# A transformer layer with attention by convolution and eight experts: logits by column groups, fp32 rows split after the gather, adds behind scatters

## The diff under test

- Logits: the 32 weight columns become the operand held in the array, and 128 tokens of each of the four batches stream past them, into partitions 32b to 32b+31 of one bank. They come out in the layout that the softmax needs. For the routing, ScalarE copies each half to SBUF and TensorE turns it back (8 transposes, in place of the 8 transposes of z_turn).
- Normalisation: two blocks of each group on ScalarE, two on GpSimd. GpSimd makes no halves any more; the table keeps fp32 rows (1,056 bytes with the gates, as before).
- Halves: made after the gather, per tile: the high one by ScalarE, the low one by VectorE, in a single buffer from which the transposing DMA reads. Tiles 0 and 1 are turned by TensorE instead (4 transposes each) and split on the way out of PSUM.
- The gather for tile n + 3 is issued in tile n (before: n + 2), and waits for the low half of tile n + 2 (before: for the transposing DMA of tile n).
- The adding DMA of projected rows comes behind the scatters of its tile, not ahead of them; y waits only for the scatters of the tile before. The waits for the landing of the last tiles' scatters are put at the ends of the nested branches, behind the inner ones.
- The first copy of x to the output is issued after the second group's normalisation and the others after every second group; before, all four behind the last load of x.

```diff
-ROW = 2 * D + 2 * NE
+ROW = D + NE
...
-                sp.wait_ge(hl_done, B * (g + 1))
-                k = B * (g % (NJ // 2))
-                sp.dma_start(xn_g[g, :, :, 0:2 * D], xh[2 * g // NJ][:, k:k + B].rearrange("p t l d -> p t (l d)").bitcast(U16)).then_inc(xn_out, 16)
-            sp.dma_start(xn_dram[TOK:TOK + PADROWS, :], zeros.bitcast(U16)).then_inc(pads_out, 16)
+                sp.wait_ge(xn_done, 2 * (g + 1))
+                sp.wait_ge(xnp_done, 2 * (g + 1))
+                sp.dma_start(xn_g[g, :, :, 0:D], xw[:, B * g:B * (g + 1), :]).then_inc(xn_out, 16)
...
             def x_turn(n):
 
-                sp.wait_ge(g_in[n % 2], 32 * (n // 2) + 32)
-                if n > 1:
-                    sp.wait_ge(g1_done, 4 * (n - 1))
+                sp.wait_ge(xlo_done, n + 1)
+                sp.wait_ge(g1_done, 4 * (n - 1))
                 for m in range(2):
                     sp.dma_start(xT[:, n % 2, :, :, m * P:(m + 1) * P].rearrange("p l k n -> p (l k) n"),
-                                 xs[:, n % 2, m, 0:2 * D].bitcast(BF16), transpose=True).then_inc(xT_in[n % 2], 16)
+                                 xh[:, m].rearrange("p l d -> p (l d)"), transpose=True).then_inc(xT_in[n % 2], 16)
...
-            x_turn(0)
...
-            def halves(t):
-
-                half = xh[2 * t // NT][:, t % (NT // 2)]
-                pool.wait_ge(xn_done, t + 1)
-                nc.gpsimd.tensor_copy(half[:, 0, :], xw[:, t, :]).then_inc(hl_hi, 1)
-                pool.wait_ge(hl_hi, t + 1)
-                nc.gpsimd.tensor_tensor(half[:, 1, :], xw[:, t, :], half[:, 0, :],
-                                        ALU.subtract).then_inc(hl_done, 1)
-
-            for t in range(NT):
-                halves(t)
-                if t in (3 * B - 1, 4 * B - 1):
-
-                    pool.wait_ge(x_in[NJ - 1], 16)
-                    for q in range(2 * (t // B) - 4, 2 * (t // B) - 2):
-                        nc.gpsimd.dma_start(out_b[q], x_cp[q]).then_inc(x_out, 16)
+            def norm(t):
+                nc.gpsimd.tensor_scalar(xw[:, t, :], xw[:, t, :], rstd[:, t:t + 1], nmr[:, t:t + 1], ALU.mult,
+                                        ALU.add).then_inc(xnp_done, 1)
+
+            for g in range(NJ):
+                pool.wait_ge(coef_done, g + 1)
+                for t in range(B * g + 2, B * (g + 1)):
+                    norm(t)
+                if g % 2 == 1:
+
+                    pool.wait_ge(x_in[g], 16)
+                    nc.gpsimd.dma_start(out_b[g // 2], x_cp[g // 2]).then_inc(x_out, 16)
...
+            def next_rows(n):
+
+                if n == 2:
+                    pool.wait_ge(gate_done, 1)
+                    pool.wait_ge(xtp_done, 1)
+                else:
+                    pool.wait_ge(gate_done, n)
+                    pool.wait_ge(xlo_done, n)
+                gather(n)
 
             def tile(n, convs, projs):
-                ahead = acc_before(n)
-                if n + 2 < NTILE:
-                    pool.wait_ge(gate_done, n + 1)
-                    pool.wait_ge(xT_in[n % 2], 32 * (n // 2) + 32)
-                    gather(n + 2)
-                if projs and projs[-1][1] % 2 == 1:
-                    add_rows(*projs[-1], ahead)
-                    ahead = ahead + 1
+                if n + 3 < NTILE:
+                    next_rows(n + 3)
                 for m in range(2):
 
                     pool.wait_ge(y_done, 2 * n + m + 1)
                     if n == 0:
                         pool.wait_ge(x_out, 16 * B)
                     if m == 0 and n > 0:
-                        pool.wait_ge(acc_out, 16 * ahead)
+                        pool.wait_ge(acc_out, 16 * acc_before(n))
                     nc.gpsimd.indirect_dma_start(
                         out=out[:, :], out_offset=bass.IndirectOffsetOnAxis(
                             ap=idt[:, 2 * n + m:2 * n + m + 1], axis=0),
                         in_=y[:, m, :], in_offset=None, compute_op=ALU.add,
                     ).then_inc(acc_out, 16)
-                if n >= MAYBE - 1:
-                    pool.wait_ge(acc_out, 16 * acc_before(n + 1))
-
-            def add_rows(b, j, ahead):
+                if projs and projs[-1][1] % 2 == 1:
+                    add_rows(n, *projs[-1])
...
+            def landed(n):
+
+                pool.wait_ge(acc_out, 16 * acc_before(n + 1))
+                if n + 3 < NTILE:
+                    pool.wait_ge(g_in, 32 * (n + 3))
+
+            def add_rows(n, b, j):
 
                 pool.wait_ge(at_done, NJ * b + j + 1)
-                pool.wait_ge(acc_out, 16 * ahead)
+                pool.wait_ge(acc_out, 16 * (acc_before(n) + 2))
...
+            next_rows(2)
+            for_tiles(pool, tile, landed)
...
+            def logits_out(h):
+
+                a.wait_ge(lg_done, NJ // 2 * (h + 1))
+                nc.scalar.activation(ez[:, h * S // 2:(h + 1) * S // 2], psz[:, h, :], ACT.Copy).then_inc(lgT_done, 1)
...
+            def x_hi(n):
+
+                if n < 2:
+                    a.wait_ge(xtp_done, n + 1)
+                    nc.scalar.activation(xT[:, n, 0].rearrange("p k n -> p (k n)"), ps_x[:, :],
+                                         ACT.Copy).then_inc(xhi_done, 1)
+                else:
+                    rows_wait(a, n)
+                    if n > 2:
+                        a.wait_ge(xT_in[(n - 1) % 2], 32 * ((n - 1) // 2))
+                    nc.scalar.activation(xh[:, :, 0, :], xs[:, :, 0:D], ACT.Copy).then_inc(xhi_done, 1)
...
-                for t in range(B * g, B * (g + 1)):
+                for t in range(B * g, B * g + 2):
                     norm(t)
                 if g + 1 < NJ:
                     std_of(g + 1)
                 if g >= 1:
                     turned_in(2 * g - 2)
                     turned_in(2 * g - 1)
-                if g == 6:
-
-                    a.wait_ge(lg_done, NT // 2)
+                if g == 5:
+                    logits_out(0)
+                if g == 7:
+
+                    a.wait_ge(lgt_done, 1)
                     nc.scalar.activation(lgz[:, 0:NT // 2, :].rearrange("p t n -> p (t n)"), ps_lg[0][:, :],
...
-            def logits(i):
-                evac_wait(pe, i)
-                for t in (2 * i, 2 * i + 1):
-                    to = ps_lg[t // (NT // 2)][:, t % (NT // 2) * NP:(t % (NT // 2) + 1) * NP]
-                    for k in range(KD):
-                        ins = nc.tensor.matmul(to, xnT[:, i, (2 * (t % 2) + k) * P:(2 * (t % 2) + k + 1) * P],
-                                               wcat[:, k, :], start=(k == 0), stop=(k == KD - 1),
-                                               skip_group_check=True)
-                    ins.then_inc(lg_done, 1)
+            def logits(g):
+
+                evac_wait(pe, 2 * g)
+                evac_wait(pe, 2 * g + 1)
+                for k in range(KD):
+                    for b in range(B):
+                        ins = nc.tensor.matmul(psz[NP * b:NP * (b + 1), g // 4, g % 4 * P:(g % 4 + 1) * P],
+                                               wcat[:, k, :],
+                                               xnT[:, 2 * g + b // 2, (2 * (b % 2) + k) * P:(2 * (b % 2) + k + 1) * P],
+                                               start=(k == 0), stop=(k == KD - 1), skip_group_check=True)
+                ins.then_inc(lg_done, 1)
+
+            def logits_turn(h):
+
+                pe.wait_ge(lgT_done, h + 1)
+                for j in range(NJ // 2):
+                    ins = nc.tensor.transpose(ps_lg[h][:, j * P:(j + 1) * P],
+                                              ez[:, (h * NJ // 2 + j) * P:(h * NJ // 2 + j + 1) * P], ident)
+                ins.then_inc(lgt_done, 1)
...
-            def z_turn():
-                pe.wait_ge(lgA_done, 1)
-                pe.wait_ge(lgB_done, 1)
-                for j in range(NJ):
-                    ins = nc.tensor.transpose(psz[:, j // 4, (j % 4) * P:(j % 4 + 1) * P],
-                                              lgz[:, B * j:B * (j + 1), :].rearrange("p b n -> p (b n)"), ident)
-                ins.then_inc(ztp_done, 1)
...
+            def x_turn(n):
+
+                rows_wait(pe, n)
+                if n > 0:
+                    pe.wait_ge(xlo_done, n)
+                for k in range(KD):
+                    for m in range(2):
+                        ins = nc.tensor.transpose(ps_x[:, k * TS + m * P:k * TS + (m + 1) * P],
+                                                  rows_of(n)[:, m, k * P:(k + 1) * P], ident)
+                ins.then_inc(xtp_done, 1)
...
-                logits(2 * g - 2)
-                logits(2 * g - 1)
-            logits(NPAIR - 2)
-            logits(NPAIR - 1)
+                logits(g - 1)
+                if g == 6:
+                    logits_turn(0)
+            logits(NJ - 1)
+            logits_turn(1)
...
+            x_turn(0)
...
+                if n < 2:
+                    pe.wait_ge(xlo_done, n + 1)
+                else:
```

(92 more changed lines are left out.)

28 lines of the change are left out of this document (12 added, 16 removed).

## The program it belongs to

```
xn = layernorm(x)                                  # x: (4, 1024, 256) fp32, 4096 tokens
z  = softmax(einsum('bse,he->bsh', xn, W_A) * SCALING, axis=1)   # 16 heads, over the tokens
v  = (xn @ W_V.T).reshape(B, S, 16, 16)
attn[b, i, h] = sum over j <= i of z[b, i - j, h] * v[b, j, h]   # a causal convolution
attn = attn.reshape(B, S, 256) @ W_O.T + b_O
logits = xn @ router_w.T                           # 8 experts, the best 2 of the softmax
ffn = sum over the 2 experts e of prob_e * (gelu(xn @ w1[e].T) @ w2[e].T)   # hidden size 1024
out = x + attn + ffn
```

## Baseline

| | |
|---|---|
| time, median of 3 runs | 542.06 us (541.96 to 544.56) |
| time of the profiled execution | 542.03 us |
| its span | 540.2 us |
| TensorE (PE) busy | 517.8 us, 96% |
| VectorE (DVE) busy | 254.2 us, 47% |
| ScalarE (ACT) busy | 248.5 us, 46% |
| GpSimd (POOL) busy | 253.5 us, 47% |
| PE busy from 0 to 20, 20 to 40, 40 to 60, 60 to 80, 80 to 100 us | 18.35, 19.96, 16.52, 19.02, 17.54 us |
| PE busy from 100 to 500, from 500 to 540 us | 399.41 us, 26.97 us |
| chain that ended last | PE 77%, DMA 10%, DVE 5%, issue 4%, POOL 2% |
| traffic | 98.10 MB, mean 182 GB/s |

### Profiler output for the unedited kernel

The page is one execution under the profiler, slowest core; times in us unless marked ns, Lnnn a source line. Parts: engine busy times, 40 slices in busy tenths (PEclk is TensorE's granted clock), DMA queues, the critical chain, the costliest instruction groups (busy, mean ns, idle before and its releaser), DMA issues.

```text
span 540.2 us, 13739 instructions
## 1 busy us (share of the span) xinstructions
PE 517.8 (96%) x4974; PEld 461.4 (85%) x4974; DVE 254.2 (47%) x523; ACT 248.5 (46%) x462; POOL 253.5 (47%) x237
## 2 busy tenths in 40 slices
PE   8999798999999999999999999999999999999990
PEld 7987676999889999999999999999999998888880
DVE  5849864444443444444544354444444544333330
ACT  4956464444443444453544444444444444444430
POOL 3999033233344453534353545454434544454633
PEclk9999799999999999999999999999999999999996
DMA  9794669899977777888989888988777676455663
GB/s 288 264 343 135 207 228 246 229 260 242 243 125 176 191 200 178 193 195 201 205 201 168 191 185 214 196 185 182 191 181 189 135 139 116 71 78 90 76 71 60
DMA packets 95136, 98.10 MB, mean 182 GB/s; under 512 B 43600, under 2 KB 74192, under 8 KB 94992
## 3 DMA queue, kind: packets, MB, share of 16 engines
q1 hardware_dynamic: 77088, 70.01, 49.6%
q0 software_dynamic: 17984, 27.18, 29.5%
HBM read 69.99 MB, written 22.45 MB: 171 GB/s over the span
## 4 chain that ended last, share of the span: by engine, by line
PE 77%; DMA 10%; DVE 5%; issue 4%; POOL 2%; SPq 1%; POOLq 0%; ACT 0%; DVEq 0%
PE bank L724 26%; PE bank L749 9%; PE bank L750 9%; PE bank L751 9%; PE bank L643 6%; DMA out<-y,list 5%; PE bank L706 5%; DMA out<-attn_rows 4%; PE bank L646 3%; PE bank L582 3%; PE bank L595 3%; PE bank L655 2%; DMA xT_split<-x_sorted 2%; PE bank L573 1%; PE bank L697 1%
## 5 line engine op out<-in xcount | busy, mean ns | idle before, releaser
L411 POOL DMA_INDIRECT out<-y,list x68 | 111.0, 1632 | 184.8 <-DMA out<-attn_rows 89.3
L724 PE MATMUL bank<-xT_split,w1s 128*128 128x256 bf16 x1632 | 184.4, 273 | 2.4 <-DMA xT_split<-x_sorted 2.4
L724 PEld LDWEIGHTS bank<-xT_split,w1s 128*128 x1632 | 159.1, 98 | 21.3 <-issue 2.8
L548 ACT ACTIVATE gelu<-bank 128x512 f32<-128x512 f32 x136 | 81.2, 597 | 173.3 <-PE bank L724 171.8
L749 PE MATMUL bank<-w2s,gelu_hi 128*128 x544 | 148.2, 272 | 0.0
L751 PE MATMUL bank<-w2s,gelu_lo 128*128 x544 | 148.3, 273 | 0.0
L750 PE MATMUL bank<-w2s,gelu_hi 128*128 x544 | 148.3, 273 | 0.0
L987 DVE TENSOR_TENSOR gelu_lo<-gelu,gelu_hi 128x512 bf16<-128x512 f32 x136 | 94.1, 694 | 99.0 <-ACT gelu_hi L549 96.9
L390 POOL DMA_INDIRECT x_sorted<-xn_table,list x72 | 77.3, 1073 | 52.2 <-issue 26.4
L549 ACT ACTIVATE gelu_hi<-bank 128x512 bf16<-128x512 f32 x136 | 80.5, 592 | 0.0
L1004 DVE TENSOR_SCALAR y<-bank,gate 128x256 f32<-128x256 f32 x68 | 31.3, 481 | 74.5 <-DMA out<-y,list 51.0
(11 more groups left out here) (124 smaller groups left out, 482.8 us busy)
## 6 DMA issues: line engine op xcount, KB each, us to landing
toeplitz<-z_reversed SPq DMA_DIRECT2D x32, 1024.0 KB, 7.5
w_stage<-w1T SPq DMA_DIRECT2D x16, 512.0 KB, 4.3
w_stage<-w2T SPq DMA_DIRECT2D x16, 512.0 KB, 5.2
x_normed<-x SPq DMA_DIRECT2D x8, 512.0 KB, 7.3
xn_table<-x_halves SPq DMA_DIRECT2D x8, 512.0 KB, 4.4
out<-attn_rows POOLq DMA_DIRECT2D x16, 256.0 KB
x_sorted<-xn_table,list POOLq DMA_INDIRECT x72, 5.4
xT_split<-x_sorted SPq DMA_TRANSPOSE x72
```

The costliest lines, as they stand in the source:

```text
L411: nc.gpsimd.indirect_dma_start(out=out[:, :], out_offset=bass.IndirectOffsetOnAxis(ap=idt[:, 2 * n + m:2 * n + m + 1], axis=0), in_=y[:, m ...
L548: nc.scalar.activation(act[:, q % 2, :], ps_h[q][:, :], ACT.Gelu)
L724: ins = nc.tensor.matmul(o, w1s[:, e, wl, k, c * P:(c + 1) * P], xT[:, n % 2, xl, k, :], start=(k == 0 and wl + xl == 0), stop=(k == KD - ...
```

## On the chip

New time over old: 0.973, so faster.

The changed kernel takes 528.64 us (median of 6, 527.89 to 529.87), the kernel before, run beside it, 543.31 us (541.57 to 546.04): a ratio of 0.973, 95% interval 0.9704 to 0.9757. The forecast was 531.7 us, between 528.0 and 536.5.

The account below looks back on a forecast made before the run. TensorE was taken to bound the kernel from first expert tile to last matmul, so gains lie ahead and behind: 542.06 less 4.5, 1.8 and 4.1 is 531.7 us, between 528.0 and 536.5.

Parts of the forecast that it names:

- TensorE bounds the tiles, and the new passes of ScalarE and VectorE stall nothing there: Expert tiles: TensorE busy throughout; ScalarE and VectorE, half idle, each get one more 128x512 pass, some 0.6 us, without stall.
- the feared way to slower: Tiles: single halves buffer keeps TensorE waiting 0.5 us in each of 34, adding 17 us, ending at 549; slower 0.05.
- Routing 4.5 us earlier, and all up to tile 0 with it: Ahead of the tiles: faster logits and earlier coefficients bring routing, and everything up to tile 0, 4.5 us earlier.
- 2.8 from two groups of logits: Logits before routing: four batches streaming into four column groups at once, 0.5 us a group where it took 1.9.
- 2 to 3 from the coefficients: Normalisation: ScalarE gives half to GpSimd, VectorE waits less, and the last coefficients come 2 to 3 us earlier.
- less 1.3: Before routing: an added ScalarE copy and four transposes cost 1.3 us against the gains.
- All up to tile 0 follows it: Between routing and tile 0: everything comes earlier by the same 4.5 us as routing.
- Tile 1's wait, 1.8 us less: Tile 1: its 2.24 us wait for the transposing DMA goes, four more transposes cost 0.4 us; 1.8 us less.
- The end, 4.1 us less: Behind the tiles: the last scatter can start at 527.7 us in place of 531.80, 4.1 us less.
- The nested waits: Kernel's end: nested landing waits, together with the gather ahead of the matmuls' end, let the last scatter start 4.1 us earlier.
- Nothing expected of the adds' new place: Tiles: issuing the adding DMAs behind their tile's scatters was expected to bring nothing.

## Review

### Why the prediction was right, and which of its terms were not

The main cause of the 14.7 us is the stage ahead of the tiles: the first matmul of the expert tiles starts at 73.23 us and not at 81.15, which is 7.9 of the 13.2 us by which the profiled spans differ. The new place of the adding DMAs lets the kernel keep that lead to the end: with the adds alone put back ahead of the scatters (and y waiting for them), the changed kernel took 531.83 us and not 528.64.

- **TensorE bounds the tiles, and the new passes of ScalarE and VectorE stall nothing there.** Right. The lead at TensorE was 10.07 us at tile 1 and 10.02 at its last matmul, with VectorE at 51% and ScalarE at 49% of the span. The single buffer of halves, the feared way to slower, held nothing up: the w1 matmuls waited 0.2 us in all.
- **Routing 4.5 us earlier, and all up to tile 0 with it.** Too small: 7.9 us at tile 0. The start of the routing gained less, 3.63 us. Here the forecast's own terms give 3.5 to 4.5 us (2.8 from two groups of logits, 2 to 3 from the coefficients, less 1.3), so its 4.5 was the top of them. A group of logits costs 0.64 us on TensorE, near the 0.5 forecast for it, and the last coefficients came 2.3 us earlier, within the forecast. With the old form of the logits put back in the changed kernel the routing began 2.1 us later and the kernel took 531.43 us. That the coefficients came earlier because GpSimd took half of the normalisation is not shown, as no run undid it alone.
- **"All up to tile 0 follows it"** is the step that was wrong: it took what lies between as of fixed length. The routing itself became 2.55 us shorter, because GpSimd no longer works beside VectorE. With 19 of the 32 splittings of normalised rows put back on GpSimd the routing took 20.99 us in place of 16.65, tile 0 came 5.1 us later, and the time was 534.59 us; 128x256 instructions with two inputs went from 0.42 us to up to 0.80, and the reductions, with one input, stayed at 0.42. The section "Specifications" of the Trainium skill's GPSIMD Engine Reference says that GpSimd's SBUF interfaces are shared with VectorE and contended by VectorE's instructions with two SBUF inputs or in a two-port mode; the trace agrees for the two inputs. Some small instructions with one input, which took 0.69 us in place of 0.20 in the worst case, would need the two-port mode by it, and no run here shows the mode.
- **The clock**, of which the forecast said nothing. Before, TensorE idled for 2.85 us ahead of its first matmuls with the one-hots (the matrices from which the token list is built) and ran the next stretch, 57 to 64 us, at a mean granted clock of 0.56. In the changed kernel the clock stayed at 1.00. Filling that gap in the kernel before with 26 matmuls took 1.74 us off the way from the first one-hot to the second convolution, which then was as long as the changed kernel's, 23.12 against 23.13 us. But only 0.7 us of it reached tile 0, which then waited 1.21 us for its transposing DMA; in the changed kernel TensorE turns that tile itself, and no DMA holds it up. That part of the change was not undone by itself.
- **Tile 1's wait, 1.8 us less.** Right, with 2.15: the wait of 2.24 us is gone, and the four transposes took 0.44 us. The 0.35 beyond the forecast is small gaps of the kernel before that were not followed up.
- **The end, 4.1 us less.** Mis-sized: 2.42 us to the last scatter, and 0.76 behind it. The latter is hardly more than single executions differ: from the last scatter's start to the end it is 7.6 us in the changed kernel, 7.8 to 8.3 in the four variants of it that left its last gathers in place, and 8.4 in the kernel before. The forecast let the last gathers be over before TensorE ended. They waited for the gates, which VectorE computes behind the last low half of gelu, and ran from 514.83 to 517.12 us, holding the scatters. With these gathers behind the scatters the last scatter came 1.6 us nearer to the last matmul, and the time was 529.3 us, no better, as the gathers then landed last. The nested waits, to which the forecast gave part of the gain, gave nothing that one run shows: with the waits in the tiles again the kernel took 528.85 us and its last scatter was as near to the last matmul. It was as near with the adds in their old place too. So neither of these alone makes the 2.42 us; which mixture of new gathers and new order does is open.
- **Nothing expected of the adds' new place.** Wrong. In the kernel before, adds and scatters, each waiting for the one before to land, were the chain of waits from 454 us to the end, and TensorE had just no wait from it. A lead ahead of the tiles runs into that chain. In the changed kernel with the old order VectorE stood 5.8 to 6.3 us at several y, and TensorE took 446.8 us for the tiles in place of 443.8; 1.2 us of that were lost behind the last such wait, at 500 us, and 1.9 in the middle of the kernel, between 260 and 382 us. The kernel before with the clock gap filled points the same way: tile 0 began 0.7 us earlier and the last matmul ended 0.6 us later. Its time, 541.91 us, is 0.9971 of the kernel before's (0.9936 to 1.0005), which leaves a small gain open.

By stages the front brought 3.4 us more than forecast, tile 1 0.35 more and the tail 0.9 less. The measured gain is 14.7 us where 10.4 were forecast, and part of the agreement in the time is luck: measured again, the kernel before took 543.31 us and not the 542.06 from which the forecast counted. From 542.06, a gain of 14.7 us would have ended at 527.4, just below the forecast range.

The column groups did run at once: in the chain of waits 16 instructions of 128 columns took 0.57 us, where four transposes of 128 columns, one behind another, took 0.44, so that 16 in turn would take some 1.8, as an estimate. The 16 of the old form, with 32 columns each, took 1.8 too. The Trainium skill, in "TensorE: Matmul & The Clock Gate", Part 3, "Measured speedup vs the span model", has 2.38 times for three column tiles of 32. No run here has three; the trace of the changed kernel shows four, at 3.2 times per group of tokens over the old form, which is another comparison: that form held the tokens, with 128 columns of weights loaded for each 32 streamed.

### What to carry to other kernels

Moving work off an engine can shorten what its neighbour does at the same time: look for VectorE's two-input instructions beside a busy GpSimd, and compare their durations with those of quiet stretches. A lead won early is kept only if no ordered chain of DMAs behind it is as long as the compute beside it: before counting on a gain, read which chain ends last, even where the bounding engine shows no idle time, and look in the middle of the kernel too, where landings can be slower than at the end. And for the tail, count all instructions that the issuing engine still has to pass behind the last release, not the last one alone.

### What the runs showed of the hardware

- VectorE beside GpSimd (the kernel with the splittings put back, against the changed kernel): a 128x256 fp32 TENSOR_TENSOR took 0.42 to 0.43 us alone and 0.50 to 0.80 beside GpSimd's casts and subtractions, a scan 0.68 and up to 1.15, a TENSOR_REDUCE of one input 0.42 in both. GpSimd's cast lengthened too, from 0.40 us to 0.59 and 0.79.
- TensorE's clock: in the kernel before, an idle stretch of 2.85 us was followed by a granted clock of 0.50 (the 1.2 GHz level) for some 6 us. The changed kernel's stretch of 2.07 us was not followed by a fall. In the kernel with the splittings put back, one of 2.53 us was followed by a fall, and so was one of 2.02 us (TensorE busy for 1.98 of the 4 us from 38 to 42). What exactly decides was not tested.
- Adding DMAs in order: in the chains behind 454 us of the kernel before, of the filled one and of the one with the adds put back, a scatter took 3.8 to 5.3 us from the start of its instruction to its landing, and an add of 256 KB 4.3 to 6.2 us. In the middle of the last two kernels, between 149 and 372 us, landings of 5.0 to 9.2 us stand in the chain.
